# Feed-forward of a decoder layer: silu and product over 1024 columns, rounding of even tiles on VectorE, their down products a step later

### Which function is being tuned?

```python
def bitlinear(x, w):                       # w1, w2: 1024 x 256, w3: 256 x 1024
    xn = rmsnorm(x)
    xq = activation_quant(xn)              # scale 127 / max |row|, round, rescale
    wq = weight_quant(w)
    return einsum('bsi,oi->bso', xq, wq)
h = silu(bitlinear(x, w1)) * bitlinear(x, w2)
return bitlinear(h, w3)
x = x + ffn(layernorm(x))
```

### What was edited?

The four up banks become two tensors of two banks each, one for the gate half and one for the up half. TensorE fills the gate half first. Silu and product are one instruction of 1024 columns a tile instead of two of 512. The rounding of even tiles goes from ScalarE to VectorE, right behind the product of the next pair's even tile. The down products of even tiles, and their finish, go from the end of step n − 1 into step n. The silu result is kept for two tiles, in a region that has come free.

```diff
@@ GpSimd, hidden_scales
-                free(pool, f_hm, 2 * n - 2)
+                for q in range(2):
+                    free(pool, f_hm[q], n - 1)
@@ VectorE
             def hidden(j):
                 free(dve, f_t3, j - 3)
-                for i in range(2):
-                    dve.wait_ge(f_sg, 2 * j + 1 + i)
-                    nc.vector.tensor_tensor(fh[:, j % 4, i * HALF:(i + 1) * HALF], bank[2 * i + 1][:, :], fsg[:, i, :],
-                                            ALU.mult).then_inc(f_h, 1)
+                dve.wait_ge(f_up, 2 * j + 2)
+                dve.wait_ge(f_sg, j + 1)
+                nc.vector.tensor_tensor(fh[:, j % 4, :], two_banks[1][:, :], fsg[:, j % 2, :],
+                                        ALU.mult).then_inc(f_h, 1)
+
+            def whole_hidden(j):
+                dve.wait_ge(f_f2, 2 * (j // 2) + 1)
+                dve.wait_ge(f_sq, j + 1)
+                nc.vector.tensor_scalar(fh[:, j % 4, :], fh[:, j % 4, :], fu[:, j // 2 % 2, 8, j % 2:j % 2 + 1],
+                                        MAGIC_HALF, ALU.mult, ALU.add).then_inc(f_hm[0], 1)
@@ VectorE, ffn_step
                 if here is not None:
                     hidden(2 * n)
+                if back is not None:
+                    whole_hidden(2 * back)
+                if last is not None:
+                    finish(2 * last)
+                if here is not None:
                     hidden_absmax(2 * n)
                     hidden(2 * n + 1)
...
                 if ffn_pair(n + 2) is not None:
                     row_stats(n + 2)
-                if back is not None:
-                    finish(2 * back)
@@ ScalarE
             def gate(j):
                 n, q = j // 2, j % 2
                 act.wait_ge(f_a, n + 1)
-                for i in range(2):
-                    act.wait_ge(f_up, 2 * j + 1 + i)
-                    free(act, f_h, 2 * j - 1 + i)
-                    nc.scalar.activation(fsg[:, i, :], bank[2 * i][:, :], ACT.Silu,
-                                         scale=fx[:, n % 2, 7, q:q + 1]).then_inc(f_sg, 1)
+                act.wait_ge(f_up, 2 * j + 1)
+                free(act, f_h, j - 1)
+                nc.scalar.activation(fsg[:, j % 2, :], two_banks[0][:, :], ACT.Silu,
+                                     scale=fx[:, n % 2, 7, q:q + 1]).then_inc(f_sg, 1)
@@ ScalarE, ffn_step
                     gate(2 * n + 1)
-                if back is not None:
-                    whole_hidden(2 * back)
                 if here is not None:
                     squares(2 * n)
@@ TensorE
-                for i in range(2):
-                    free(pe, f_h, 2 * j - 1 + i)
-                    for u in range(2):
+                for u in range(2):
+                    free(pe, (f_sg, f_h)[u], j)
+                    for i in range(2):
                         for k in range(KH):
-                            ins = nc.tensor.matmul(bank[2 * i + u][:, :], fqT[:, n % 2, q, k, :],
+                            ins = nc.tensor.matmul(bank[2 * u + i][:, :], fqT[:, n % 2, q, k, :],
@@ TensorE, ffn_step
                     up(2 * n)
                 if last is not None:
+                    down(2 * last)
                     transpose_hidden(2 * last + 1)
...
                     transpose_rows_of(n + 1)
-                if back is not None:
-                    down(2 * back)
```

More of the change, by code:

```diff
@@ L75, in sem @@
             return stack.enter_context(nc.semaphore(name))
-        bank = [stack.enter_context(nc.psum_tensor(f"bank{i}", [P, 512], F32)) for i in range(8)]
+        two_banks = [stack.enter_context(nc.psum_tensor(f"two_banks{i}", [P, 1024], F32)) for i in range(2)]
+        bank = [two_banks[i // 2][:, i % 2 * 512:i % 2 * 512 + 512] for i in range(4)]
+        bank += [stack.enter_context(nc.psum_tensor(f"bank{i}", [P, 512], F32)) for i in range(4, 8)]
         class Region:
@@ L257, in decoder_layer @@
         fqT = work_region.take([P, 2, 2, KH, P], BF16)
-        fsg = work_region.take([P, 2, HALF])
+        raw_region.at = 0
+        fsg = raw_region.take([P, 2, F])
         fh = work_region.take([P, 4, F])
@@ L310, in decoder_layer @@
                 "wo", "res", "xout"))
-        (f_mean, f_c, f_far, f_f1, f_a, f_qm, f_t1, f_qT, f_up, f_sg, f_h, f_sq, f_amax, f_f2, f_hm, f_t3,
+        (f_mean, f_c, f_far, f_f1, f_a, f_qm, f_t1, f_qT, f_up, f_sg, f_h, f_sq, f_amax, f_f2, f_t3,
          f_down, f_o) = (
             sem("f_" + n) for n in (
-                "mean", "c", "far", "f1", "a", "qm", "t1", "qT", "up", "sg", "h", "sq", "amax", "f2", "hm", "t3",
+                "mean", "c", "far", "f1", "a", "qm", "t1", "qT", "up", "sg", "h", "sq", "amax", "f2", "t3",
                 "down", "o"))
         f_hT = [sem("f_hT_even"), sem("f_hT_odd")]
+        f_hm = [sem("f_hm_even"), sem("f_hm_odd")]
         const_ffn = sem("const_ffn")
@@ L977, in hidden @@
                 free(dve, f_t3, j - 3)
-                for i in range(2):
-                    dve.wait_ge(f_sg, 2 * j + 1 + i)
-                    nc.vector.tensor_tensor(fh[:, j % 4, i * HALF:(i + 1) * HALF], bank[2 * i + 1][:, :], fsg[:, i, :],
-                                            ALU.mult).then_inc(f_h, 1)
+                dve.wait_ge(f_up, 2 * j + 2)
[7 more added lines that the diff above has]
+                                        MAGIC_HALF, ALU.mult, ALU.add).then_inc(f_hm[0], 1)
             def hidden_absmax(j):
-                dve.wait_ge(f_h, 2 * j + 2)
+                dve.wait_ge(f_h, j + 1)
                 nc.vector.tensor_reduce(fu[:, j // 2 % 2, 1, j % 2:j % 2 + 1], fh[:, j % 4, :], AX.X, ALU.max,
@@ L1257, in whole_hidden @@
                 nc.scalar.activation(fh[:, j % 4, :], fh[:, j % 4, :], ACT.Identity, bias=magic[:, 2:3],
-                                     scale=fu[:, j // 2 % 2, 8, j % 2:j % 2 + 1]).then_inc(f_hm, 1)
+                                     scale=fu[:, j // 2 % 2, 8, j % 2:j % 2 + 1]).then_inc(f_hm[1], 1)
             def squares(j):
-                act.wait_ge(f_h, 2 * j + 2)
+                act.wait_ge(f_h, j + 1)
                 nc.scalar.activation(fsq[:, j % 2, :], fh[:, j % 4, :], ACT.Square,
@@ L1484, in transpose_hidden @@
             def transpose_hidden(j):
-                pe.wait_ge(f_hm, j + 1)
+                pe.wait_ge(f_hm[j % 2], j // 2 + 1)
                 if j < 2:
```

### What did one profiled run look like?

One profiled execution on the slowest core, in us unless ns is written; L12 is line 12 of the kernel. 1 busy time (PEld: TensorE's weight loads), 2 busy tenths in 40 slices (PEclk: granted clock), 3 DMA queues, 4 the chain that ended last, 5 costly groups with the idle time before them and its releaser, 6 DMA issues. The chain is left out here.

```text
span 330.4 us, 4210 instructions
## 1 busy us (share of the span) xinstructions
PE 195.6 (59%) x1099; PEld 116.8 (35%) x1106; DVE 222.8 (67%) x627; ACT 229.4 (69%) x499; POOL 144.2 (44%) x263
## 2 busy tenths in 40 slices
PE   0950540564564622698866973926456787777764
PEld 0220430343343411466543642513113444444443
DVE  4569627938889647547879898442748768787621
ACT  1578898698888823677967787433618879798971
POOL 5640276011001283866664523263073776767330
PEclk9995555556777855656998597657758989789957
DMA  6999684900051131335433500000000000000010
GB/s 190 348 346 313 171 226 117 380 5 0 6 168 64 64 95 34 105 86 96 64 73 69 83 2 1 0 1 0 2 0 0 33 18 32 33 19 32 16 49 32
DMA packets 24775, 27.87 MB, mean 84 GB/s; under 512 B 3888, under 2 KB 21808, under 8 KB 24752
## 3 DMA queue, kind: packets, MB, share of 16 engines
q1 hardware_dynamic: 22640, 21.81, 21.3%
q0 software_dynamic: 2112, 5.79, 9.1%
HBM read 21.79 MB, written 5.80 MB: 84 GB/s over the span
## 5 line engine op out<-in xcount | busy, mean ns | idle before, releaser
L1479 PE MATMUL bank<-row_region,work_region 128*128 128x512 bf16 x121 | 34.8, 434 | 6.6 <-DVE work_region L980 4.2
L1389 PE MATMUL bank<-ident,work_region 128*128 128x128 f32 x56 | 15.2, 447 | 38.1 <-ACT work_region L1135 38.1
L521 POOL DMA_INDIRECT raw_region<-expert_rows,tok_slot x32 | 31.2, 975 | 14.3 <-issue 8.1
L1251 ACT ACTIVATE work_region<-bank,work_region 128x512 f32<-128x512 f32 x32 | 21.9, 687 | 16.8 <-PE bank L1479 9.1
L980 DVE TENSOR_TENSOR work_region<-bank,work_region 128x512 f32<-128x512 f32 x32 | 22.0, 690 | 15.7 <-ACT work_region L1251 15.0
L515 POOL TENSOR_TENSOR m<-m,minus_half 128x4 f32<-128x4 f32 x7 | 8.0, 1149 | 49.0 <-DVE m L918 49.0
L1510 PE MATMUL bank<-row_region,work_region 128*128 128x256 bf16 x128 | 21.6, 325 | 8.4 <-DVE work_region L991 6.0
L1389 PEld LDWEIGHTS bank<-ident,work_region 128*128 128x128 f32 x56 | 8.0, 202 | 43.9 <-ACT work_region L1135 43.9
L1479 PEld LDWEIGHTS bank<-row_region,work_region 128*128 128x128 bf16 x128 | 13.1, 111 | 25.4 <-issue 14.5
L509 POOL DMA_INDIRECT work_region<-centred_rows,slot_tok x12 | 11.8, 980 | 21.6 <-DVE slot_tok L836 18.2
L1339 ACT ACTIVATE work_region<-bank,work_region 128x256 f32<-128x256 f32 x32 | 14.7, 472 | 8.8 <-DVE work_region L1083 8.8
(11 more groups left out here) (255 smaller groups left out, 611.6 us busy)
## 6 DMA issues: line engine op xcount, KB each, us to landing
digit_region<-in_L_ffn_w_dram SPq DMA_DIRECT2D x3, 1024.0 KB, 7.1
centred_rows<-row_region SPq DMA_DIRECT2D x1, 2080.0 KB, 15.6
x_sb<-in_x_dram SPq DMA_DIRECT2D x4, 512.0 KB, 7.6
digit_region<-in_x_by_feature_dram SPq DMA_DIRECT2D x4, 512.0 KB, 8.4
raw_region<-in_L_attn_Wg_dram SPq DMA_DIRECT2D x1, 2048.0 KB, 13.7
work_region<-in_ctx_dram SPq DMA_DIRECT2D x8, 256.0 KB, 2.7
out_dram<-work_region SPq DMA_DIRECT2D x16, 128.0 KB, 1.7
expert_rows<-raw_region SPq DMA_DIRECT2D x3, 512.0 KB, 3.2
```

The lines of the kernel that those rows point to most:

```text
L521: nc.gpsimd.indirect_dma_start(yg[:, k, j, :], None, y_dram, bass.IndirectOffsetOnAxis(ap=tok_slot[:, k, j:j + 1], axis=0)).then_inc(yg_in ...
L1251: nc.scalar.activation(fsg[:, i, :], bank[2 * i][:, :], ACT.Silu, scale=fx[:, n % 2, 7, q:q + 1]).then_inc(f_sg, 1)
L1389: ins = nc.tensor.transpose(bank[4 + t // 2][:, c:c + P], qm[:, n % 2, t, k * P:(k + 1) * P], ident[:, :])
L1479: ins = nc.tensor.matmul(bank[2 * i + u][:, :], fqT[:, n % 2, q, k, :], up_q[u][:, k, i * HALF:(i + 1) * HALF], start=(k == 0), stop=(k == ...
```

### How long did it take before?

| what | value |
|---|---|
| median of 3 runs | 332.67 us (332.55 to 332.74) |
| the profiled execution's own time | 332.65 us |
| its span | 330.4 us |
| busy: PE, DVE, ACT, POOL | 195.6, 222.8, 229.4, 144.2 us |
| mean granted TensorE clock | 0.739 |
| busy between 270 and 280 us: DVE, ACT, POOL | 8.88, 9.14, 6.64 us, granted clock 1.00 |
| busy between 290 and 300 us: DVE, ACT, POOL | 7.41, 8.01, 6.79 us, granted clock 0.83 |
| start of each step's first rounding (line 1257) | 250.63, 260.99, 271.79, 281.18, 291.75, 302.53, 311.82, 319.54 us |
| start of each step's first silu (line 1251), 6 steps | 246.24, 256.70, 267.65, 276.94, 287.50, 298.39, 307.68 us |
| copy back on VectorE (line 991), mean | 682 ns |

### What was expected?

The prediction took a VectorE-GpSimd ring to bound the feed-forward: five turns +8.6 us, last two steps −0.4, first rounding about −1, drain −0.5, net +6.7 us, giving 339.5 us, range 335.0 to 344.5.

### Faster or slower?

Change in run time: +1.6%.

| | before | after |
|---|---|---|
| median | 332.61 us (329.96 to 332.74, 4 runs) | 335.87 us (335.27 to 336.65, 4 runs) |
| span of the profiled execution | 330.4 us | 334.1 us |
| busy: PE, DVE, ACT, POOL | 195.6, 222.8, 229.4, 144.2 us | 193.6, 223.6, 216.8, 147.4 us |
| start of each step's first rounding | 250.63, 260.99, 271.79, 281.18, 291.75, 302.53, 311.82, 319.54 us | 247.77, 259.11, 271.09, 283.07, 295.05, 307.03, 315.81, 323.68 us |

The kernel became slower: the ratio is 1.0159, 95% interval 1.0112 to 1.0206. The ratio takes undisturbed executions alone, so it is not the quotient of the two medians: it stands for about 5.3 us, where the medians lie 3.3 us and the spans 3.7 us apart.

What follows compares the result with a forecast made beforehand.

Steps and rivals of the forecast that it cites:

- a ring: VectorE's statistics, GpSimd's centring and scales, then the rounding, closing once a step; the change adds VectorE work, about 5.6 us.
- What bound the kernel before: Feed-forward before the change: bound less by a busy engine than by a VectorE-GpSimd loop, near 9.3 us a turn.
- The length of a turn: Feed-forward step after the change: 6.5 us from statistics to rounding plus 5.6 us of VectorE work, 12.1 us.
- Five turns: The five feed-forward steps that hold statistics: 60.5 us against 51.9 before, +8.6 us.
- The first rounding: Start of the feed-forward: the rounding, now behind one product, comes about 1 us earlier.
- The last two turns and the drain: End of the feed-forward: last two steps, without statistics, gain about 0.4 us; the drain, rounding on two engines, gains 0.5.
- The sum: Whole kernel: all gains and losses of the feed-forward together, net +6.7 us.
- The rival for a faster kernel: GpSimd's 5.34 us hides behind VectorE's queue; six steps take 53, not 61.4 us; kernel about 324 us; chance of faster 0.12.

### Why was the prediction right, and where its sum was off?

The prediction was slower, 339.5 us with a range of 335.0 to 344.5; measured were 335.87 us, near the low end of the range. The main cause it named is the one that the runs show, a ring, that is a closed loop of waits through VectorE and GpSimd. VectorE's row statistics release GpSimd's centring, after which GpSimd makes the scales of the hidden tile, and these release the rounding. Before, the rounding was on ScalarE and the next statistics followed soon after. The change put the rounding on VectorE ahead of a finish, a maximum, a product, another finish and another maximum, and all of them came between it and the next statistics: 5.43 us from the rounding to the statistics instead of about 2.8. A turn below is the time from one step's first rounding to the next step's. With the statistics alone moved ahead of the rounding, the same instructions took 320.77 us, 15.1 us less, and a turn fell from 11.98 to 9.25 us with VectorE's busy time 8.24 us in both.

- **What bound the kernel before.** The prediction called it bound by the same ring. That was so in one of its five turns at most (9.39 us, with GpSimd's scales ready at 281.15 and the rounding at 281.18 us). In the other four, of 10.4 to 10.8 us, the scales were ready 1.3 to 1.5 us ahead of the rounding, which stood behind ScalarE's silus. The forecast did not hang on it, since its five turns before, 51.9 us, were read from the trace.
- **The length of a turn.** Forecast: 12.1 us. Measured: 11.98 us, four times in a row, at a granted TensorE clock of 1.00 and of 0.72 alike. The rounding is 0.75 us, not the 0.84 put down for it from a 2048-column row.
- **Five turns.** Forecast: 60.5 us against 51.9 before, +8.6. Measured: 307.03 − 247.77 = 59.3 us, +7.4. The first of the five is only 11.34 us: no finished tiles exist yet in its step, so from the rounding (247.77) to the statistics (252.57) VectorE needs 4.8 instead of 5.43 us. Counting it as a full turn was the larger part of the error, 0.8 of the 1.2 us.
- **The first rounding.** Forecast: about 1 us earlier. Measured: 2.9 us earlier (247.77 against 250.63). This is the largest mis-sized term. Before, the rounding stood on ScalarE behind four silus, the last at 250.05; now it stands behind one product at 246.63. Some 0.8 us of it is no effect of the order: the first silu of the feed-forward itself began at 245.41 instead of 246.24 us.
- **The last two turns and the drain.** Forecast: −0.4 and −0.5 us. Measured: 8.78 + 7.87 = 16.65 us against 17.01, −0.4; and 334.1 − 323.68 = 10.4 us against 10.9, −0.4. Both hold.
- **The sum.** By the two traces −2.9 + 7.4 − 0.4 − 0.4 = +3.7 us, which is the difference of the spans, 334.1 − 330.4. Forecast was +6.7. The trace before is of one of that kernel's longer executions (332.65 us; later runs had a median of 331.15), and the ratio of 1.0159 stands for about 5.3 us, so the sum was nearer to the effect of the change than this comparison of two traces makes it look.
- **The rival for a faster kernel**, that GpSimd's 5.34 us hide behind VectorE's queue and the kernel takes about 324 us, did not come in the changed kernel: VectorE waited 1.21 and 2.4 us in each turn for GpSimd. It is what happens once the statistics stand early: 320.77 us.
- **What the prediction did not price.** The down products of even tiles moved a step later on TensorE. Their finish on VectorE moved with them, into the ring, and was counted there (0.39 us a turn). On TensorE the ring seems to hide them in the changed kernel: a turn has one length at either clock, and no product in the steady turns waits for TensorE. A run of the changed kernel with them in their old place was not made, so this is argued and not shown. With the rounding back on ScalarE, the kernel took 331.7 us with the later down products and finish and 326.64 us without, so they cost 5.1 us there (4.2 by the ratios). That is about as much as the rounding on VectorE added on top of them, 335.87 − 331.7 = 4.2 us. The wide silus and products alone are worth 3.3 us by the ratio to the kernel before (0.9899, 0.9838 to 0.9961) and 4.5 us by the medians.

When only the rounding was put behind the finish and one maximum, five turns took 54.1 us instead of 59.3, but the kernel 334.19 us, not the 329 that the ring alone promised: in every other step the first product then waited for the up products on TensorE, the first rounding came 2.5 us later and the last two turns took 1.4 us more. The ring is the main cause in the kernel as changed; just under it lies a second limit through TensorE. How large that one would be with early statistics and the down products back in their old place was not tried.

### What carries over to other kernels?

When work moves to another engine's queue, ask which waits it brings along and what stands behind it there: add up the whole loop, from an instruction through the other engines back to its own next turn, instead of the engine's busy time. A turn of constant length that doesn't move with TensorE's clock while no engine is full is a sign of such a loop. The cheap cure is to put the instruction that starts the loop (here a small statistic with its inputs long ready) ahead of the one that waits at its end.

### What did the runs show of the hardware?

The rounding on VectorE took 0.75 us for 1024 float32 columns, where the maximum over as many took 1.21 us and ScalarE's rounding of the same tile 1.24 us. The Trainium skill, "VectorE: DVE Perf Modes", section "Mode 2×_2P — use both read ports for one tensor", states that an operation with a single source in SBUF can process two elements a cycle; the trace agrees with a shorter time, not with half of it.

One GpSimd instruction became longer with nothing changed in it. It works on 128 × 2 numbers and starts just after VectorE's rounding. Before, in GpSimd's timeline:

```profile
281.25 0.19 POOL L554 TENSOR_TENSOR work_region<-work_region 128x2 f32<-128x2 f32 x1
```

After, the same instruction and the rounding beside it:

```profile
283.07 0.75 DVE L991 TENSOR_SCALAR work_region<-work_region 128x1024 f32<-128x1024 f32 x1 [2.41 <-POOL work_region L585]
...
283.13 0.74 POOL L558 TENSOR_TENSOR work_region<-work_region 128x2 f32<-128x2 f32 x1
...
283.96 0.22 POOL L559 TENSOR_SCALAR work_region<-work_region 128x2 f32<-128x2 f32 x1
```

It grew from 0.19 to 0.74 us and ended 0.05 us after the rounding (283.87 against 283.82); over its eight executions the median went from 194 to 736 ns. In the kernel with the rounding back on ScalarE the same instruction took 0.19 to 0.20 us every time. With the rounding behind the maximum it took 0.73 to 0.74 us in the three steps where it began just after the rounding, and 0.20 us where it began before it (270.97 against 271.02 us). The Trainium skill, "SBUF — State Buffer", section "SBUF: two separate sides", describes such a wait: VectorE and GpSimd share a port pair, and when VectorE's instruction is in a mode that uses two ports, the one of the two that starts second is blocked for the whole of the other's instruction. The traces agree for the case that GpSimd comes second. It costs 0.55 us of GpSimd a turn, at a place that is not on the ring.
